# Four layers in one program: the third layer's context turned for the fourth, fillings, one round of sums, early keys, and three engines' programs without loops

## The chip, the cores and the metric

The kernel runs on one core of a Trainium2 chip, as one program with its own instruction streams for TensorE (PE), VectorE (DVE), ScalarE (ACT), GpSimd (POOL) and SyncE (SP, which only issues transfers). The metric is the time of one execution on the device in microseconds (us).

## The reference

Eight batches of 56 rows of 128 numbers pass through four layers. Each layer is an attention of these rows over a context of 1500 x 128 numbers per batch, with 16 heads, and a feed-forward part. Cut to what matters here:

```python
ctx, x: (8, 1500, 128), (8, 56, 128)
x = x + L0_xattn(LN(x), ctx, ctx)           # softmax(q k^T) v, heads of 8
x = x + L0_ffn(LN(x))                       # a recurrence over the 8 batches
x = x + L1_xattn(LN(x), ctx, ctx, mask)     # the same with a mask
x = x + L1_ffn(LN(x))                       # 2 of 8 experts
# third layer: only the 32 largest scores of a row count
scores = einsum('bhqa,bhka->bhqk', q, k) * SCALE
cutoff = top_k(scores, 32)[0][..., -1:]
w = softmax(where(scores >= cutoff, scores, -inf))
x = x + einsum('bhqk,bhka->bhqa', w, v)
x = x + L2_ffn(LN(x))                       # 2 of 8 experts and a shared one
# fourth layer: heads of 64, keys and values of LN(ctx) and of LN(x) itself
kv = concatenate([LN(ctx), LN(x)], axis=1) @ Wkv
x = x + softmax(q k^T) v @ Wo
x = x + L3_ffn(LN(x))
```

## The kernel before

One function, `megakernel`, holds a program for each engine; the order in each is written out by hand, and the engines meet through semaphores (`stand` waits for a count and moves it on). The profile shows its stages one after the other: the first layer's attention (43 to 356 us), the recurrence (356 to 391), the second layer's attention (397 to 687), its experts (690 to 764), the third layer's attention (770 to 1406, its end to 1426), its experts (to 1470), the fourth layer's attention (1480 to 1914) and a last product.

*Second layer* (`rows_pe`, `rows_act`, `rows_dve`). A step takes 1500 scores of 112 rows (L832), transposes the exponentials of an earlier step (L848) and weighs the values with them (L866). Keys and values of the next batch are made in the same steps, an "item" at a time: `kt` (L791, a third of the keys) or `v` (L796, a part of the values). The table `SLOTS` says which step has which item. Items of the first batch are also made in the recurrence (`value_piece`, for its first three steps); its later steps have a 224-column product there that nobody reads (L1369).

*Third layer* (`top_pe`, `top_act`, `top_dve`, and `weights` of GpSimd). There are 56 tiles, seven for each batch; step j of a batch is its tile j. A tile is 128 rows (head and query) of 1500 scores. TensorE makes the scores (`scores`, L1188), three tiles ahead. ScalarE copies the first half out of PSUM (`SUB`, L1735), since VectorE forms two halves of pairwise larger and smaller values (L2243, L2247), and copies all scores (`ST`, L1744). VectorE finds the 32nd largest value by rounds of MAX8 (L2211) and MATCH_REPLACE8 (L2215) and writes it to `limit` (L2275). GpSimd sets the scores below it to zero and multiplies by the exponentials (L670, L674); TensorE transposes the weights (L1202) and weighs the values (L1214). For each batch there are also products for the keys from the transposed context `CT` (`keys`, L1171), the folding of two weight matrices for the fourth layer (`fold_weights`, L1155 and L1156), and the sum over heads (`add_heads`, L1247), which VectorE adds to the rows (`add`, L2309).

*Fourth layer* (`unit_pe`, `unit_act`, `unit_dve`, `add_exponentials` of GpSimd). A unit is half the heads of a batch: 448 columns (head and query). In a slot TensorE weighs the values of the unit before (L1007, three parts) and makes this unit's scores, transposed, in 13 chunks of 125 context rows (L973). ScalarE copies the chunks out (L1632), VectorE keeps a running maximum (L2079, L2076) and joins it (L2084). TensorE transposes the maximum (`maxima_turn`, L987), VectorE reduces it (L2098) and puts it on a diagonal (L2090), and TensorE spreads it over the partitions (`maxima_spread`, L994), so that VectorE can subtract it from the scores (L2106) and ScalarE take the exponentials. GpSimd adds chunks 0 to 3 and 4 to 7 of the exponentials (L719) into `EA`; TensorE sums `EA`, then chunks 8 to 11, over the partitions (`sums`, L1023, two rounds). In every other slot TensorE transposes the next batch's normalized context, which serves as its keys (`prepare`, L968, 12 transposes), ScalarE copies that out (L1626), and GpSimd copies the context as values (L712).

`fill(n)` issues n products of 128x448 that nobody reads. In the stages with steps or units the first and last batches are written straight and those between run in a loop (`Fori`).

Of the kernel before, what the change touches and what calls it, by code (L numbers as in the profile page):

```python
# [17 lines left out]
T = NB * NQ  # L18
# [44 lines left out]
class Items:  # L63


    def __init__(self, layer):
        self.order = [SLOTS[layer][at] for at in sorted(SLOTS[layer])]
        self.prep = [w for w in self.order if w[0] not in FINISH]
        self.slots = SLOTS[layer]
# [21 lines left out]
    def at(self, b, j, half):  # L91

        what = self.slots.get((j, half))
# [15 lines left out]
def plan():  # L109

    return (("xt", 0), ("xt", 1), ("xt", 2), ("xt", 3)), CH + 1
# [5 lines left out]
def per_turn():  # L117

    late, chunks = plan()
    n = 4 * chunks + 2 * len(late)  # L120
    assert n % 3 == 0
    return n


def ahead():

    late, chunks = plan()
    return len(late) + chunks + 2 * chunks + len(late)
# [18 lines left out]
class Ring:  # L147
# [5 lines left out]
    def next(self):  # L153

        self.k += 1
        return (self.skip + self.k - 1) % 3, self.base + self.k

# [14 lines left out]
def megakernel(nc, A, scratch, normal, out):  # L172
    ctx = ExitStack()
    with ctx:
# [77 lines left out]
        QB = sb("QB", [D, NH, 2, HQ])  # L252
        QP = sb("QP", [D, 2, NH * NQ])
# [103 lines left out]
        def prologue_bank(layer, p):  # L357

            at = (((0, 1, 2, 3, 0, 1, 3, 4, 5, 3), (0, 1, 2, 3, 2, 3, 2)))[layer][p]
# [18 lines left out]
        def _(sp):  # L378
# [82 lines left out]
            keep(NB - 1)  # L461
            context(0, NAT[:, :, :], "nat_in2")
            weights3(0)
            with sp.Fori(1, NB) as b:
                stand(sp, S("nat_used2"), b + PRIME)
                context(b, NAT[:, :, :], "nat_in2")
                stand(sp, S("k_ps2"), 3 * b + PRIME)
                transposed(b, CT[:, :], "ct_in2")
                weights3(b)
            sp.wait_ge(S("nat_used2"), NB + PRIME)  # L470
            with sp.Fori(0, NB) as b:
                stand(sp, S("v3_ready"), 4 * b + PRIME)
                stand(sp, S("xt_made"), b + PRIME)
                sp.dma_start(NAT[:, :, :], normal[bass.ds(b, 1), :, :, :].rearrange("a p c d -> p (a c) d"))\
                  .then_inc(S("nat_in3"), 16)
# [6 lines left out]
            sp.wait_ge(S("ct_saved"), 16 * NB + 16)  # L482
# [3 lines left out]
        def _(pool):  # L486
# [8 lines left out]
            for name in ("nat_used0", "nat_used2", "v3_ready", "xt_made", "k_ps2", "w3_turned", "w3_folded", "scores_out",  # L495
# [43 lines left out]
            def queries(layer):  # L539
# [23 lines left out]
                pool.wait_ge(S("hm4_made"), 1)  # L563
# [54 lines left out]
            pool.wait_ge(S("mask_made"), 1)  # L618
# [72 lines left out]
            for k in range(NT, 2 * NT):  # L691
# [1795 lines left out]
```

## Time and profile before

| | |
|---|---|
| three runs | 1920.19, 1924.92, 1928.04 us; median 1924.92 |
| profiled execution | 1924.66 us, its span 1922.9 us |
| instructions | 33144 |
| busy, share of the span | TensorE 85%, weight loads 49%, VectorE 71%, ScalarE 54%, GpSimd 37% |
| transfers | 62.31 MB, mean 32 GB/s |

A busy share is a mean over stages in which different engines are the limit; the stretches below show it by stage. Weight loads overlap the products. In the table of stretches a line gives the stretch, its length, for PE, weight loads, DVE, ACT and POOL the busy time and the number of records, and then the granted clock, the share of the DMA engines and GB/s. "Granted clock" is the share of TensorE's full clock that it was given.

### The profile page before, as it was taken

What the parts mean: (1) busy time and instruction counts of PE and PEld (TensorE: products, weight loads), DVE (VectorE), ACT (ScalarE), POOL (GpSimd) and SP (SyncE); (2) the same over time, 40 slices, a digit from 0 to 9 for tenths busy, and PEclk for the clock granted to TensorE, in tenths of its full rate; (3) what the DMA queues carried; (4) which work ended last, traced back from release to release, by engine and by line L of the source; (5) the groups of instructions that cost most, each with busy time, mean ns of one, the idle gap of its engine ahead of it and who ended that gap; (6) DMA issues with size and microseconds to landing.
All of it is one profiled execution on the core that took longest, in us unless ns stands there. A gap on an engine that the chain in (4) does not pass through costs nothing.

```text
span 1922.9 us, 33144 instructions
## 1 busy us (share of the span) xinstructions
PE 1633.7 (85%) x11300; PEld 951.0 (49%) x11300; DVE 1372.3 (71%) x2330; ACT 1030.3 (54%) x1523; POOL 714.0 (37%) x336
## 2 busy tenths in 40 slices
PE   5999999889999998577676776776769999999998
PEld 3666666646666666233333433343346444444443
DVE  3666666356555622999999999999933777677765
ACT  3555666456666652455554555554544655455542
POOL 3000031044244201476666666666631332222321
PEclk9999999999999998788887888888769999999999
DMA  3100024002211201101011010110000000000000
GB/s 107 47 36 32 35 75 125 17 33 74 73 48 54 80 1 52 32 1 38 6 33 38 0 38 4 34 38 0 22 1 1 32 17 17 16 12 5 15 0 5
DMA packets 20753, 62.31 MB, mean 32 GB/s; under 512 B 3421, under 2 KB 10638, under 8 KB 20656
## 3 DMA queue, kind: packets, MB, share of 16 engines
q1 hardware_dynamic: 17632, 53.50, 8.2%
q0 software_dynamic: 3024, 7.60, 1.5%
q8 instruction: 50, 0.82, 0.2%
q14 instruction: 47, 0.39, 0.1%
HBM read 48.57 MB, written 12.52 MB: 32 GB/s over the span
## 4 chain that ended last, share of the span: by engine, by line
PE 61%; issue 15%; DVE 14%; ACT 5%; DMA 2%; DVEq 1%; POOL 1%; SPq 1%; ACTq 0%; POOLq 0%
PE TR L848 9%; PE PS L973 8%; PE PS L832 7%; PE PS L1188 5%; DVE m L2211 5%; PE PO L866 4%; PE PM L1007 4%; PE PO L1007 4%; PE PS L796 3%; DVE VV L2215 2%; PE TR L1404 2%; PE PS L791 2%; DVE ACC L2215 2%; DMA CT<-ctx_transposed 2%; PE PS L1395 2%
## 5 line engine op out<-in xcount | busy, mean ns | idle before, releaser
L1188 PE MATMUL PS<-KTT,QP 128*128 128x500 f32 x336 | 242.9, 882 | 137.2 <-ACT ST L1744 118.9
L670 POOL TENSOR_SCALAR ST<-ST,limit 128x1500 f32<-128x1500 f32 x56 | 227.7, 4065 | 209.7 <-DVE limit L2275 209.7
L848 PE MATMUL TR<-ident,ST 112*125 112x112 f32 x1536 | 220.8, 280 | 1.6 <-issue 0.8
L848 PEld LDWEIGHTS TR<-ident,ST 112*125 112x125 f32 x1536 | 192.6, 190 | 59.2 <-issue 57.4
L1547 ACT ACTIVATE ST<-TR 125x448 f32<-125x448 f32 x256 | 138.6, 542 | 149.6 <-PE TR L848 149.6
L1188 PEld LDWEIGHTS PS<-KTT,QP 128*128 128x128 f32 x336 | 90.1, 284 | 259.5 <-issue 147.9
L2211 DVE MAX8 m<-VV 128x8 f32<-128x750 f32 x224 | 202.8, 926 | 0.0
L1538 ACT ACTIVATE ST<-ST,least_r 112x1500 f32<-112x1500 f32 x128 | 196.7, 1537 | 5.4 <-DVE least_r L1943 5.4
L1632 ACT ACTIVATE ST<-PS 125x448 f32<-125x448 f32 (+1 forms) x208 | 112.3, 542 | 155.1 <-PE PS L973 154.8
L674 POOL TENSOR_TENSOR ST<-ST 128x1500 f32<-128x1500 f32 x56 | 188.6, 3369 | 15.6 <-POOL ST L670 15.6
L542 POOL TENSOR_TENSOR QP<-ACC,hm 128x672 f32<-128x672 f32 x15 | 19.6, 1306 | 461.2 <-PE PS L832 356.9
L973 PE MATMUL PS<-QP,KTT 128*125 128x448 f32 (+1 forms) x416 | 172.0, 549 | 4.2 <-ACT ST L1632 3.4
L1943 DVE CUSTOM_DVE_ANT_1 ST<-PS,none 112x1500 f32<-112x1500 f32 x64 | 110.1, 1720 | 68.3 <-PE PS L832 67.1
L1943 DVE CUSTOM_DVE_ANT_0 ST<-PS,MM 112x1500 f32<-112x1500 f32 x64 | 110.1, 1720 | 64.0 <-PE PS L832 64.0
L719 POOL TENSOR_TENSOR mats<-ST 125x1792 f32<-125x1792 f32 x16 | 65.8, 4115 | 234.0 <-ACT ST L1637 234.0
L832 PE MATMUL PS<-KTT,QP 32*112 32x500 f32 x768 | 142.7, 630 | 3.2 <-DVE least_r L1943 2.3
L1955 DVE COPY ST<-TR 125x448 f32<-125x448 f32 x128 | 79.7, 623 | 87.4 <-PE TR L848 86.3
L2215 DVE MATCH_REPLACE8 VV<-m,VV 128x750 f32<-128x750 f32 x140 | 128.9, 924 | 0.9 <-issue 0.9
L1735 ACT ACTIVATE SUB<-PS 128x750 f32<-128x750 f32 x56 | 44.6, 797 | 158.2 <-PE PS L1188 158.2
L866 PE MATMUL PO<-ST,VV 125*17 125x112 f32 x3072 | 123.5, 263 | 0.0
L1202 PEld LDWEIGHTS TR<-ident,ST 128*125 128x125 f32 x672 | 94.3, 203 | 53.4 <-issue 41.1
L1792 ACT ACTIVATE ST<-TR 125x512 f32<-125x512 f32 x168 | 94.3, 597 | 47.9 <-PE TR L1202 47.6
(347 smaller groups left out, 3026.2 us busy)
## 6 DMA issues: line engine op xcount, KB each, us to landing
NAT<-in_ctx SPq DMA_DIRECT2D x20, 750.0 KB
CT<-ctx_transposed SPq DMA_DIRECT2D x12, 750.0 KB, 10.8
ctx_transposed<-CT SPq DMA_DIRECT2D x8, 750.0 KB, 3.3
ctx_normal<-NAT SPq DMA_DIRECT2D x8, 750.0 KB
NAT<-ctx_normal SPq DMA_DIRECT2D x8, 750.0 KB
big<-in_L_ffn_W POOLq DMA_DIRECT2D x2, 2048.0 KB, 13.0
ST<-in_ctx SPq DMA_DIRECT2D x4, 750.0 KB
ST<-ctx_transposed SPq DMA_DIRECT2D x4, 750.0 KB, 4.2
```

The costliest lines, as they stand in the source:

```text
L670: pool.tensor_scalar(P[:, k % 2, :], SC[:, k % 2, :], limit[:, k % 2:k % 2 + 1], None, ALU.is_ge).then_inc(S("reached"), 1)
L674: pool.tensor_tensor(P[:, k % 2, :], P[:, k % 2, :], E[:, :], ALU.mult).then_inc(S("p_ready2"), 1)
L832: mm = pe.matmul(PS[0:PAIR, n, 0:500], QP[rows_, par, at:at + PAIR], KTT[rows_, par, n * 500:(n + 1) * 500], start=True, stop=True)
L848: mm = pe.transpose(TR[0:CK, (k + r) % 2, m * PAIR:(m + 1) * PAIR], RP[0:PAIR, k % RING, c * CK:(c + 1) * CK], ident[0:PAIR, 0:PAIR])
L866: mm = pe.matmul(PO[QUAD * m:QUAD * m + VW, 0:PAIR], VP[0:CK, par, 4 * r + m, j, :], PR[0:CK, k % 2, 4 * r + m, :], start=(r == 0), stop=( ...
L973: pe.matmul(o, KTT[:, par, c * CK:c * CK + size(c)], QP[:, par, half * UNIT:(half + 1) * UNIT], start=True, stop=True).then_inc(made, 1)
L1007: mm = pe.matmul(o[:, 0:UNIT], V3[0:size(c), par, c, :], SU[0:size(c), up, c, :], start=(c == 0), stop=(c == chunks - 1))
L1188: mm = pe.matmul(PS[:, n, 0:500], QP[:, par, 128 * j:128 * j + 128], KTT[:, par, n * 500:(n + 1) * 500], start=True, stop=True)
L1538: act.activation(RP[0:PAIR, k % RING, :], RP[0:PAIR, k % RING, :], ACT.Exp, scale=-1.0, bias=least_r[:, k % RING:k % RING + 1]).then_inc(S ...
L1943: dve.tensor_tensor_reduce(out=RP[0:PAIR, k % RING, :].rearrange("p (n x) -> p n x", n=ROLLS), in0=PS[0:PAIR, 0:ROLLS, 0:500], in1=mask, s ...
L2211: return mark(dve.max(into[:, 8 * r:8 * r + 8], of))
L2215: return mark(dve.match_replace(out=of, in_to_replace=found[:, 8 * r:8 * r + 8], in_values=of, imm_value=LOWEST))
```

## The change

- **Context turned in the third layer.** `turn_context` transposes the normalized context of batch b on TensorE in three groups of four (one at step 1, two at step 5), ScalarE copies it to `TURNED`, and SP writes it to the scratch in DRAM. In the fourth layer SP loads keys and values from there straight into their places; `prepare` and GpSimd's copy of the values are gone. SP's order in the third layer is new: the context is loaded twice for each batch (as it is, then normalized), and the transposed context of batch b + 2 leaves at the end of step 5 of batch b.
- **Fillings.** In the third layer two products that nobody reads stand ahead of each tile's scores, after the wait for VectorE's pairs, and two at the end of each step.
- **The end of the third layer.** VectorE makes the weights of the last two tiles itself, in one instruction each. The last folding goes to another bank and stands after the last head groups. `add` moves from step 6 to step 5.
- **One round of sums.** VectorE adds chunks 8 to 11 of the exponentials into `EA` at the end of a slot; `sums` has four products, behind the next slot's fourth score chunk.
- **Early keys.** Seven items of the second layer's second batch are made in the recurrence (five in place of the 224-column product) and just after it, and leave the first batch's steps.
- **No loops.** The programs of TensorE, VectorE and ScalarE are written out; GpSimd and SP keep loops.

```diff
     def at(self, b, j, half):
+        if self.layer == 1 and isinstance(b, int) and b == 0:
+            return None
...
+            def third(b):
+                normal_in(b)
+                weights3(b)
+                stand(sp, S("k_ps2"), turned_before(b, 2) + 1 + PRIME)
+                if not (isinstance(b, int) and b == NB - 1):
+                    context(b + 1, NAT[:, :, :], "nat_in2")
...
+            with sp.Fori(0, NB - 2) as b:
+                third(b)
+                transposed(b + 2, CT[:, :], "ct_in2")
+                keep_turned(b)
...
-                pool.tensor_copy(V3[0:CK, par, 0:CH, :], NAT[:, :, :]).then_inc(S("v3_ready"), 1)
...
-                with pe.Fori(0, NB // 2 - 1) as i:
+                for i in range(0, NB // 2 - 1):
...
-                    if p == 0 and not (isinstance(u, int) and u == UNITS - 1):
-                        sums(u, up)
...
                 def sums(u, up):
                     stand(pe, S("sums_out3"), u + PRIME)
-                    stand(pe, S("added3"), u + 1)
-                    for r in range(2):
-                        for m in range(4):
-                            e = EA[:, m, :] if r == 0 else SU[0:CK, up, 8 + m, :]
-                            mm = pe.matmul(PS[QUAD * m:QUAD * m + 1, 3, 0:UNIT], ones[0:CK, 0:1], e,
-                                           start=(r == 0), stop=(r == 1))
+                    stand(pe, S("joined3"), u + 1)
+                    for m in range(4):
+                        mm = pe.matmul(PS[QUAD * m:QUAD * m + 1, 3, 0:UNIT], ones[0:CK, 0:1], EA[:, m, :],
+                                       start=True, stop=True)
...
                         scores(2)
                         scores(3)
+                        if not first:
+                            sums(u - 1, (s - 1) % 2)
...
-                    if prep and s % 2 == 0:
-                        prepare(ring, b + 1)
...
+                def turn_context(b, n):
...
+                    for m in range(4):
+                        mm = pe.transpose(PS[:, 3, m * CK:(m + 1) * CK], NAT[:, 4 * n + m, :], ident[0:CK, 0:CK])
+                    mm.then_inc(S("k_ps2"), 1)
...
                         pe.wait_ge(S("pairs_made2"), g)
+                        if not (isinstance(g, int) and g < 3):
+                            fill(2, TR[:, k % 2, 0:T])
                         pe.wait_ge(S("scores_out"), g + PRIME)
...
+                    if j in (1, 5):
+                        turn_context(b, j // 5)
                     weigh(i, k)
+                    if j == 5:
+                        turn_context(b, 2)
...
+                    if not (isinstance(g, int) and g + 4 >= TILES):
+                        fill(2, TR[:, (k + 1) % 2, 0:T])
...
-                fold_weights(NB - 1)
                 add_groups(NB // 2 - 1, 2 * NT - 1)
-                pe.wait_ge(S("w3_saved"), NB)
+                fold_weights(NB - 1, 2)
...
-                if t < 3:
-                    value_piece(t)
-                else:
-                    pe.matmul(PS[:, 3, 0:2 * PAIR], ident[:, :], ones[:, 0:1].to_broadcast([128, 2 * PAIR]),
-                              start=True, stop=True)
+                value_piece(t)
...
-            ln_pe(2, XN, 6)
+            value_piece(NB)
+            value_piece(NB + 1)
+            ln_pe(2, XN, 4)
...
                     if not last:
                         join_max((s + 1) % 2, running)
+                    stand(dve, S("added3"), u + 1)
+                    dve.tensor_tensor(EA, EA, SU[0:CK, s % 2, 8:12, :], ALU.add).then_inc(S("joined3"), 1)
...
-                    elif tail and j == 6:
+                    elif tail and j == 5:
                         between = [None, None, lambda: add(b - 1, i, (k // NT + 1) % 2)]
...
+                        if isinstance(g, int) and g >= TILES - 2:
...
+                            dve.scalar_tensor_tensor(P[:, at, :], SC[:, at, :], limit[:, at:at + 1], E[:, :],
+                                                     ALU.is_ge, ALU.mult).then_inc(S("p_ready2"), 1)
```

TensorE in the fourth layer, one slot of the last batch before the change (L987 transposes the maxima, `DG` is the diagonal, `mats` is `EA`):

```order
L1007 MATMUL PM<-ST,VV 128x448 x4
L1023 MATMUL PS<-mats,ones 1x448 x4
L1023 MATMUL PS<-ST,ones 1x448 x4
L987 MATMUL TR<-ident,ACC 112x125 x4
L973 MATMUL PS<-QP,KTT 125x448 x2
L994 MATMUL TR<-DG,ones 125x448
L973 MATMUL PS<-QP,KTT 125x448 x2
L1030 MATMUL TR<-SUB,pick 128x448
L1007 MATMUL PM<-ST,VV 128x448 x4
L973 MATMUL PS<-QP,KTT 125x448 x4
L1007 MATMUL PM<-ST,VV 128x448 x5
```

The same slot after the change (L1057 weighs, L1036 transposes the maxima, L1021 makes scores, L1043 spreads):

```order
L1057 MATMUL PO<-ST,VV 128x448 x4
L1036 MATMUL TR<-ident,ACC 112x125 x4
L1021 MATMUL PS<-QP,KTT 125x448 x2
L1043 MATMUL TR<-DG,ones 125x448
L1021 MATMUL PS<-QP,KTT 125x448 x2
L1069 MATMUL PS<-mats,ones 1x448 x4
L1076 MATMUL TR<-SUB,pick 128x448
L1057 MATMUL PO<-ST,VV 128x448 x4
L1021 MATMUL PS<-QP,KTT 125x448 x4
L1057 MATMUL PO<-ST,VV 128x448 x5
```

The eight products of the two rounds stood ahead of the transposes of the maxima; four now stand behind the fourth score chunk.

VectorE in the same slot before, from the last subtraction of the maximum (L2110) to the column maximum of the next unit:

```order
L2110 TENSOR_TENSOR ST<-ST,TR 56x448
L2071 TENSOR_TENSOR ACC<-ST 125x896
L2079 TENSOR_TENSOR ACC<-ACC,ST 125x896 x4
L2076 TENSOR_TENSOR ACC<-ACC,ST 56x448
L2084 TENSOR_TENSOR ACC<-ACC 125x448
L2098 TENSOR_REDUCE rmx<-TR 112x4
```

And after:

```order
L2181 TENSOR_TENSOR ST<-ST,TR 56x448
L2142 TENSOR_TENSOR ACC<-ST 125x896
L2150 TENSOR_TENSOR ACC<-ACC,ST 125x896 x4
L2147 TENSOR_TENSOR ACC<-ACC,ST 56x448
L2155 TENSOR_TENSOR ACC<-ACC 125x448
L2234 TENSOR_TENSOR mats<-mats,ST 125x1792
L2169 TENSOR_REDUCE rmx<-TR 112x4
```

The addition (L2234) stands between the joined maximum and the column maximum.

TensorE in the third layer, step 5 of a batch, before (L1188 scores, L1202 and L1214 the weighing; REGISTER_ALU rows are the loop's address arithmetic):

```order
L1188 MATMUL PS<-KTT,QP 128x500 x3
L1200 REGISTER_ALU
L1202 MATMUL TR<-ident,ST 125x128 x4
L1200 REGISTER_ALU
L1202 MATMUL TR<-ident,ST 125x128 x4
L1238 MATMUL PM<-stack,LT 128x27
L1211 REGISTER_ALU
L1214 MATMUL PO<-ST,VV 27x128 x4
L1202 MATMUL TR<-ident,ST 125x128 x4
L1211 REGISTER_ALU
L1214 MATMUL PO<-ST,VV 27x128 x4
L1211 REGISTER_ALU
```

And after (L817 fillings, L1245 scores, L1226 turns the context, L1259 and L1271 the weighing):

```order
L817 MATMUL TR<-ones,ident 128x448 x4
L1245 MATMUL PS<-KTT,QP 128x500 x3
L1226 MATMUL PS<-ident,NAT 128x125 x4
L1259 MATMUL TR<-ident,ST 125x128 x8
L1295 MATMUL PM<-stack,LT 128x27
L1271 MATMUL PO<-ST,VV 27x128 x4
L1259 MATMUL TR<-ident,ST 125x128 x4
L1271 MATMUL PO<-ST,VV 27x128 x8
L1226 MATMUL PS<-ident,NAT 128x125 x4
L817 MATMUL TR<-ones,ident 128x448 x4
```

Four fillings stand ahead of each tile's scores, with the wait for VectorE's pairs between the second and the third, and two groups of turns stand around the weighing; the address rows are gone.

## Rows read from the trace of the kernel before

**Rows 1.** Table of two stretches, each engine's busy time and granted clock.

```profile
770.00:1406.00 636.00, 442.40 (x2597) 240.44 (x2597) 617.55 (x1090) 329.39 (x441) 418.76 (x116) 0.82 0.07 22
1526.00:1883.00 357.00, 357.00 (x1238) 166.44 (x1230) 260.01 (x211) 191.51 (x276) 99.20 (x52) 1.00 0.03 13
```

**Rows 2.** Chain that ended last, fourth layer: start us, us, what.

```profile
1575.55 0.57 PE TR L987 x4
...
1599.70 0.57 PE TR L987 x4
...
1600.27 1.51 PE PS L973 x4
...
1619.04 1.58 PE PS L968 x12
...
1625.34 0.57 PE TR L987 x4
```

**Rows 3.** In time, fourth layer, a unit in straight code: start, us, instruction.

```profile
1879.93 0.62 DVE L2084 TENSOR_TENSOR ACC<-ACC 125x448 f32<-125x448 f32 x1
...
1881.49 0.93 PE L1023 MATMUL PS<-mats,ones 125*1 125x448 f32 x8
...
1883.11 0.64 PE L987 MATMUL TR<-ident,ACC 125*112 125x125 f32 x4
...
1883.78 0.68 DVE L2098 TENSOR_REDUCE rmx<-TR 112x4 f32<-112x500 f32 x1 [3.23 <-PE TR L987]
...
1885.17 1.02 PE L994 MATMUL TR<-DG,ones 112*125 112x448 f32 x2 [1.43 <-DVE DG L2090]
```

**Rows 4.** Durations of one line: ns least/median/most, first and last start, form.

```profile
L2106 DVE TENSOR_TENSOR ST<-ST,TR x45: 2008/2012/2022, 1529.5 to 1893.6; 125x1792 f32<-125x1792 f32 x45
...
L719 POOL TENSOR_TENSOR mats<-ST x16: 3988/3995/5092, 1515.0 to 1892.1; 125x1792 f32<-125x1792 f32 x16
```

**Rows 5.** Waits, third layer: who <- for whom: us in total, times, longest.

```profile
DVE VV L2243 <- ACT SUB L1735: 14.2, 10, 5.7
...
DVE ACC L2243 <- ACT SUB L1735: 5.5, 7, 1.7
...
DVE ACC L2215 <- issue: 2.2, 2, 1.1
```

**Rows 6.** In time, third layer, two steps.

```profile
904.97 2.78 PE L1188 MATMUL PS<-KTT,QP 128*128 128x500 f32 x6 [0.42 <-ACT ST L1744]
...
907.01 0.17 DVE L2275 TENSOR_REDUCE limit<-least 128x1 f32<-128x17 f32 x1
...
916.23 4.40 PE L1188 MATMUL PS<-KTT,QP 128*128 128x500 f32 x6 [3.48 <-ACT KTT L1719]
...
917.72 0.17 DVE L2275 TENSOR_REDUCE limit<-least 128x1 f32<-128x17 f32 x1
...
920.57 0.91 PE L1247 MATMUL PS<-ZS,same 128*56 128x32 f32 x14
```

**Rows 7.** In time, the end of the third layer's attention.

```profile
1406.14 0.17 DVE L2275 TENSOR_REDUCE limit<-least 128x1 f32<-128x17 f32 x1
...
1414.26 2.07 PE L1202 MATMUL TR<-ident,ST 128*125 128x128 f32 x8 [2.81 <-POOL ST L674]
```

**Rows 8.** In time, TensorE, second layer's attention: scores that begin a step.

```profile
420.03 1.10 PE L832 MATMUL PS<-KTT,QP 32*112 32x500 f32 x6
...
424.34 1.10 PE L832 MATMUL PS<-KTT,QP 32*112 32x500 f32 x6
...
655.37 1.10 PE L832 MATMUL PS<-KTT,QP 32*112 32x500 f32 x6
...
659.01 1.10 PE L832 MATMUL PS<-KTT,QP 32*112 32x500 f32 x6
```

**Rows 9.** In time, VectorE in the recurrence: an instruction that begins a step.

```profile
371.24 0.22 DVE L2349 TENSOR_TENSOR gtmp<-gates,cst 128x56 f32<-128x56 f32 x1 [2.17 <-ACT gates L1838]
...
373.61 0.22 DVE L2349 TENSOR_TENSOR gtmp<-gates,cst 128x56 f32<-128x56 f32 x1 [1.77 <-ACT gates L1838]
```

More of the change, by code:

```diff
@@ L125, in ahead @@
 def ahead():
-    late, chunks = plan()
-    return len(late) + chunks + 2 * chunks + len(late)
+    return 3 * CHUNKS + SKIPPED
 class Count:
@@ L477, in _ @@
+            with sp.Fori(1, NB // 2) as i:
+                for par in range(2):
+                    b = 2 * i + par
+                    stand(sp, S("weighed3"), 2 * b - 3 + WEIGHED)
+                    stand(sp, S("keys_in3"), 16 * b)
+                    keys3(b, par)
+                    stand(sp, S("weighed3"), 2 * b - 2 + WEIGHED)
+                    stand(sp, S("values_in3"), 16 * b)
+                    values3(b, par)
             for h in range(2):
@@ L898, in piece @@
                 def piece(p, after):
-                    prepare(prologue_bank(layer, p), 0, 0, 0, items.prep[p], after)
+                    n = len(items.prep)
+                    prepare(prologue_bank(layer, p), p // n, p // n, 0, items.prep[p % n], after)
                 if start == "early":
@@ L1102, in slot @@
                     scores(9)
-                    for c in range(10, chunks):
+                    for c in range(10, CH):
                         scores(c)
-                    if prep and s % 2 == 0:
-                        prepare(ring, b + 1)
+                    scores(CH, SKIPPED if prep and s % 2 == 0 else 0)
                 ring = Ring(0, 0)
-                prepare(ring, 0)
-                ln_pe(6, XN, 1)
+                ln_pe(6, XN, 4)
                 ln_pe(7, XN2, 2)
@@ L1126, in unit_pe @@
                 assert n0 == ahead()
-                with pe.Fori(0, NB // 2 - 1) as i:
+                for i in range(0, NB // 2 - 1):
                     ring = Ring(i * turn + n0, n0)
@@ L1271, in top_pe @@
                     step(0, k)
-                with pe.Fori(0, NB // 2 - 1) as i:
+                for i in range(0, NB // 2 - 1):
                     for k in range(NT, 3 * NT):
@@ L1600, in rows_act @@
                     step(0, k)
-                with act.Fori(0, NB // 2 - 1) as i:
+                for i in range(0, NB // 2 - 1):
                     for k in range(TILES_B, 3 * TILES_B):
@@ L1673, in slot @@
                         sums_out()
+                    if not first and not last:
+                        act.wait_ge(S("joined3"), u)
                     copies(range(8, chunks))
-                    if prep and s % 2 == 0:
-                        prepare(ring, b + 1, par)
                 ring = Ring(0, 0)
                 std_act(6)
-                prepare(ring, 0, 0)
                 turned_act(6)
@@ L1704, in unit_act @@
                 assert n0 == ahead()
-                with act.Fori(0, NB // 2 - 1) as i:
+                for i in range(0, NB // 2 - 1):
                     ring = Ring(i * turn + n0, n0)
@@ L1812, in top_act @@
                     step(0, k)
-                with act.Fori(0, NB // 2 - 1) as i:
+                for i in range(0, NB // 2 - 1):
                     for k in range(NT, 3 * NT):
@@ L2037, in rows_dve @@
                 base = n[0] + cnt.k
-                with dve.Fori(0, NB // 2 - 1) as i:
+                for i in range(0, NB // 2 - 1):
                     cnt = Count(i * marks + base)
@@ L2314, in top_dve @@
                 base = n[0]
-                with dve.Fori(0, NB // 2 - 1) as i:
+                for i in range(0, NB // 2 - 1):
                     k = 0
```

203 lines of the change are left out of this document (118 added, 85 removed).

## The prediction

> **What bounds the kernel now.** I read the table of stretches first, then the chain that ended last, then the waits of the one stage in which TensorE is not the bound, and last the rows in time around each edit.
>
> The table [rows 1] splits the two largest stages. In the third layer's attention (770 to 1406 us) VectorE is busy 617.55 of 636 us, and TensorE 442.40 at a granted clock of 0.82: VectorE is the bound, and TensorE works with pauses. In the fourth layer's attention (1526 to 1883) TensorE is busy all 357.00 us at full clock, VectorE 260.01. So an instruction taken from TensorE counts in the fourth layer in full, and in the third layer only what VectorE waits for counts. The chain says the same [rows 2]: it runs down TensorE's queue without a gap, and from one unit's transposes of the maxima to the next, 1575.55 to 1599.70, are 24.15 us; where the 12 transposes of `prepare` stand in the unit (1619.04), it is 1599.70 to 1625.34, 25.64.
>
> The sum is made against the profiled execution, 1924.66 us (span 1922.9 and 1.76 around it), which lies 0.26 below the median of 1924.92. The three runs spread over 7.85 us, so 0.5%, 9.6 us, is about what a measurement can tell from no change.
>
> **Fourth layer.** *Transposes gone.* Keys and values now arrive by DMA in their final place. A unit with `prepare` is 25.64 - 24.15 = 1.49 us longer [rows 2]. There are seven such units (the eighth `prepare` stands in the prologue; I count it as nothing): 7 x 1.49 = 10.4 us gained. The new DMAs are issued over a unit, 24 us, ahead of their use and move what the old ones moved, so I charge them nothing; were that cover gone, one transfer would be exposed for each batch, which falls under the first rival's size.
>
> *One round of sums.* The two rounds on TensorE start at 1881.49 and end where the transposes of the maxima start, 1883.11 [rows 3]: 1.62 us, so 0.81 a round. Fifteen units: 12.2 us gained.
>
> *What the addition costs.* VectorE now adds 125x1792 elements after it has joined the maxima and ahead of the column maximum. The nearest row is its 125x1792 pass of 2.01 us [rows 4]. The joined maximum ends at 1879.93 + 0.62 = 1880.55, the addition then at 1882.6. From the column maximum to TensorE's spread it takes 1885.17 - 1883.78 = 1.39 [rows 3], so the spread can start at 1883.95. TensorE, with no sums ahead, starts its transposes of the maxima at 1881.49, is done with them after 0.57 and with the two score chunks behind them after another 1.51 [rows 2], at 1883.57. It would wait 0.38, with a semaphore's passage 0.4, in each unit: 15 x 0.4 = 6 us lost. What stands behind the spread on TensorE (chunks 2 and 3, the sums, the weighing) moves with it. From below the cost is nothing (if VectorE joins 0.4 earlier), from above the pass takes as long as GpSimd's of the same size, 4.00 us [rows 4], and the wait is 2.4. I take 0.4, since VectorE's own row is the nearest. Fourth layer: 10.4 + 12.2 - 6 = 16.6 us gained.
>
> Here a rule speaks against the reading. The Trainium skill, Perfetto Trace Analysis, section Identifying the Most-Contended Engine, says that the busy share of matmuls is a poor measure of how close TensorE is to its limit, and that the share of weight loads should be used. By that rule 166.44 us of loads in 357 would leave TensorE half idle, and what is taken from it might bring nothing. The 1.49 us that a unit with `prepare` is longer speaks against it, and the sum goes by that.
>
> **Third layer.** VectorE's step is 917.72 - 907.01 = 10.71 us [rows 6]. In the stage it waits for ScalarE's copies of the scores 14.2 + 5.5 = 19.7 us in 17 pieces [rows 5]. The two longest, 5.7 and 1.7, I put to the stage's start and leave; 12.3 remain. Their source is TensorE's clock: the same six score passes took 2.78 us at 904.97 and 4.40 at 916.23 [rows 6], after a pause of some us. The fillings keep TensorE busy. Four a tile, each 1.51 / 2 = 0.75 us [rows 2], make 3.0. TensorE's work in the stage is 442.40 us at 0.82, at full clock 363, or 6.5 a tile; with the fillings 9.5 of VectorE's 10.71, and the 12 turns of a batch, about 1.5 us over seven tiles, add 0.2. It fits, with 1 us over, though not in each tile, since keys, folds and head sums bunch. I take two thirds of the 12.3: 8.2 gained; bounds 0 and 12.3.
>
> VectorE's loop ends: 2.2 us in two waits with no releaser [rows 5], gone with the loop: 2.2 gained. `add` in step 5 in place of 6 now comes soon after TensorE's sum of heads, which starts at 920.57 and takes 0.91 [rows 6]. Waiting there costs nothing at best and 7 x 0.91 = 6.4 at worst; I take 2 lost, near a third, because TensorE is to be earlier. Behind that wait stands VectorE's own next search, so it counts in full.
>
> The end: from the last limit, 1406.14 + 0.17 = 1406.31, to TensorE's transposes at 1414.26 are 7.95 us of GpSimd [rows 7], which is two weights of a tile one after the other. VectorE now does the last two tiles in one pass each, 2.01 x 1500 / 1792 = 1.68 by size, both ahead of TensorE: 7.95 - 3.36 = 4.6, less 0.2 for semaphores, 4.4 gained. If the pass went at GpSimd's pace the gain would be nothing.
>
> Third layer: 8.2 + 2.2 - 2 + 4.4 = 12.8 gained. The turning of the context itself lies on TensorE, ScalarE and SP's queue; none of them is the bound here. SP has three transfers more for each batch (the context once more, the turned one out, and later the keys), all issued a step or more ahead of the engine that waits for them; the transposed context of batch b + 2 now leaves at the end of step 5 of batch b, behind them in the queue. If the turning or these made TensorE late it would be part of the second rival.
>
> **Second layer.** Seven items leave the first batch. A step with a value item is 424.34 - 420.03 = 4.31 us, one without 659.01 - 655.37 = 3.64 [rows 8]: 0.67 each; I take the key items, which are no shorter, at the same: 4.7 gained. Five items now stand in the recurrence where a dummy stood. The idle time of VectorE ahead of a step was 2.17 after a piece and 1.77 after a dummy [rows 9]: 5 x 0.40 = 2.0 lost. The other two replace fillings. Net 2.7.
>
> **Loops unrolled.** Beyond the 2.2 counted I charge nothing: units and steps written straight are as long as those of the loop. The Trainium skill, Runtime: NRT & Kernel Launch, section Instruction fetch mechanics, says that the sequencer streams sequential code in blocks ahead of need and that a taken branch out of its window costs a fetch; the 1.1 us waits at the loop ends agree.
>
> **Sum.** 16.6 + 12.8 + 2.7 = 32.1 us; 1924.66 - 32.1 = 1892.6.
>
> **The rivals.**
> A. The addition stalls TensorE longer, because it waits for GpSimd's partial sum or is slowed while GpSimd works. For it: GpSimd's pass takes 4.00 against 2.01 [rows 4]. Against it: GpSimd's pass starts early in the unit. At 1 us more in each unit 15 us are lost: 1908; at 2 us more 1923. Chance 0.13.
>
> B. The fillings hold TensorE past VectorE's step. It decides when TensorE's mean work per tile exceeds 10.71, that is 1.0 above my estimate. Then the 8.2 are not gained, and at 0.4 over in 52 tiles 20.8 are lost: 1892.6 + 29 = 1922. For it: extras bunch, and the fillings wait in the queue ahead of real work. Against it: VectorE needs the scores only later in its step. Chance 0.09.
>
> C, on the other side. Straight code must be fetched, and a fetch that isn't hidden stops an engine. The price is at most what a loop end shows, 1.1 us [rows 5]. At 32.1 / 1.1 = 29 exposed fetches on the bounding engine the gain is gone, at 38 it is slower by over 0.5%: some 1935. Against it: the steps at 655.37 and the unit at 1881.49, both straight code, show no such gap [rows 3, 8]. Chance 0.08.
>
> D. TensorE's queue is not the limit of the fourth layer (the skill's rule above), so its 16.6 are not gained: 1909. The 1.49 us of `prepare` speak against it. Chance 0.04.
>
> **How the numbers follow.** The forecast's own case has 0.66, with its own range 1879 (no stall in the fourth layer, 6.0; all waits gone, 4.1; no late `add`, 2.0; rest unpriced) to 1905. The low end is 1875, for the terms counted as nothing; the high end 1915 takes in A's middle and D, and leaves B and C out. Faster by over 0.5% (below about 1915): 0.66, D, and most of A, 0.82 and a little of B, together 0.84. Within 0.5%: the rest of A and most of B, 0.08. Slower: C, 0.08.
>
> **What the profile after would show.** The unit of the fourth layer 24.15 - 0.81 + 0.4 = 23.74 us from transposes to transposes, alike in all units but those that project; VectorE's addition near 2.0; TensorE idle about 0.4 ahead of the spread. In the third layer a granted clock near 1, score passes near 2.78, waits for the copies of the scores under 4 us plus the start; the step still 10.71. The second layer's first batch in 3.64 a step. The forecast is wrong if TensorE waits over 1 us ahead of the spread, if VectorE's step grows past 10.8, or if waits with no releaser appear in straight code.

## The result

The changed kernel takes 1892.2 us (median of four runs, 1888.77 to 1893.43), the kernel before 1922.74 beside it (four runs); the ratio is 0.9835, with a 95% interval of 0.9808 to 0.9862. The forecast was 1892.6. The total agrees, but not by the way that was worked out: the steps of the third layer gave a quarter of their forecast, and the second layer twice its own.

The profiled execution of the changed kernel is its shortest run, 1888.77 us with a span of 1887.1, so 35.9 us under the profiled one of before, where the medians differ by 30.5. The table says where they lie, between marks that both traces have (start of the instruction named, us):

| mark | before | after | gained up to it from the mark above |
|---|---|---|---|
| last `add` of the first layer (VectorE) | 355.81 | 350.11 | 5.7 |
| first scores of the second layer taken (VectorE) | 398.70 | 393.08 | -0.1 |
| first limit of the third layer | 786.38 | 775.20 | 5.6 |
| last limit of the third layer | 1406.14 | 1392.98 | 2.0 |
| first transposes of the maxima, fourth layer | 1501.67 | 1481.40 | 7.1 |
| last transposes of the maxima | 1883.11 | 1847.65 | 15.2 |
| end of the span | 1922.9 | 1887.1 | 0.3 |

Of the first 5.7, 5.0 lie ahead of the first `add` of the first layer: it starts at 109.56 before and 104.58 after, and in the nine profiles of the changed kernel and of those made from it below, whose first layer has the same code, anywhere from 104.36 to 110.10. The change cannot be credited with them. From the first `add` to the last are 246.25 us before and 245.24 to 245.68 in the nine; this layer's programs were written out too, and the 0.7 may come from that, which no run shows alone. Without the 5.0 about 31 us are left, as the medians show.

### The profile page after: what moved, and what is told of

Its sections match the earlier page's. It is cut to its first block, busy times and chain, and to the rows that moved or that the text cites. A ratio compares the mean times of both kernels' runs of the same rounds, so it can differ in the third digit from the quotient of the medians.

```text
span 1887.1 us, 31033 instructions
## 1 busy us (share of the span) xinstructions
PE 1706.1 (90%) x11584; PEld 991.3 (53%) x11584; DVE 1392.4 (74%) x2345; ACT 1032.0 (55%) x1518; POOL 687.5 (36%) x324
## 3 DMA queue, kind: packets, MB, share of 16 engines
q1 hardware_dynamic: 20976, 71.94, 11.2%
## 4 chain that ended last, share of the span: by engine, by line
PE 53%; DVE 21%; issue 13%; POOL 6%; ACT 5%; SPq 0%; DMA 0%; DVEq 0%; POOLq 0%; ACTq 0%
PE TR L905 9%; PE PS L889 7%; PE PS L1021 6%; DVE m L2283 5%; PE PO L923 4%; POOL ST L728 3%; PE PM L1057 3%; POOL ST L732 3%; PE PS L853 3%; DVE VV L2287 3%; DVE ACC L2287 2%; PE PO L1057 2%; DVE ST L2014 2%; PE TR L1467 2%; PE TR L817 2%
## 5 line engine op out<-in xcount | busy, mean ns | idle before, releaser
L728 POOL TENSOR_SCALAR ST<-ST,limit 128x1500 f32<-128x1500 f32 x54 | 219.5, 4065 | 201.9 <-DVE limit L2347 201.9
L817 PE MATMUL TR<-ones,ident 128*128 128x448 f32 x434 | 198.2, 588 | 39.3 <-DVE VV L2319 32.0
L732 POOL TENSOR_TENSOR ST<-ST 128x1500 f32<-128x1500 f32 x54 | 181.7, 3365 | 15.1 <-POOL ST L728 14.8
L1021 PE MATMUL PS<-QP,KTT 128*125 128x448 f32 (+1 forms) x416 | 173.0, 552 | 4.2 <-ACT ST L1689 3.4
L1245 PE MATMUL PS<-KTT,QP 128*128 128x500 f32 x336 | 161.3, 618 | 9.5 <-ACT ST L1809 9.5
L817 PEld LDWEIGHTS TR<-ones,ident 128*128 128x128 f32 x434 | 79.8, 198 | 131.0 <-issue 68.7
L1809 ACT ACTIVATE ST<-PS 128x1500 f32<-128x1500 f32 x56 | 79.5, 1420 | 123.6 <-DVE VV L2319 123.6
## 6 DMA issues: line engine op xcount, KB each, us to landing
CT<-ctx_transposed SPq DMA_DIRECT2D x12, 750.0 KB, 10.8
```

What stands on the lines that cost most here:

```text
L728: pool.tensor_scalar(P[:, k % 2, :], SC[:, k % 2, :], limit[:, k % 2:k % 2 + 1], None, ALU.is_ge).then_inc(S("reached"), 1)
L732: pool.tensor_tensor(P[:, k % 2, :], P[:, k % 2, :], E[:, :], ALU.mult).then_inc(S("p_ready2"), 1)
L817: pe.matmul(o, ident[:, :], ones[:, 0:1].to_broadcast([128, T]), start=True, stop=True)
L1021: pe.matmul(o, KTT[:, par, c * CK:c * CK + size(c)], QP[:, par, half * UNIT:(half + 1) * UNIT], start=True, stop=True).then_inc(made, 1 + ...
L1245: mm = pe.matmul(PS[:, n, 0:500], QP[:, par, 128 * j:128 * j + 128], KTT[:, par, n * 500:(n + 1) * 500], start=True, stop=True)
```

## The profile after

The table of stretches, as in [rows 1]: the third layer, and the middle of the fourth.

```profile
770.00:1406.00 636.00, 553.08 (x3211) 307.13 (x3212) 612.99 (x1088) 345.81 (x476) 411.13 (x114) 0.95 0.12 39
1495.00:1847.00 352.00, 346.93 (x1063) 159.26 (x1062) 285.60 (x232) 187.02 (x259) 94.42 (x48) 1.00 0.08 27
```

In the third layer TensorE is now busy 553 us at a granted clock of 0.95 (442 at 0.82 before, in the same stretch of time; the stage now ends 13 us sooner): the fillings are there and the clock stays near its upper level. In the fourth layer TensorE has pauses, 5 us in 352, and VectorE is busier.

The fourth layer in time, a unit of the changed kernel, beside [rows 3]. L2155 joins the maxima, L2234 is the addition, L1036 transposes the maxima, L2169 reduces them, L1043 spreads, L1069 is the one round of sums.

```profile
1551.21 0.59 PE L1036 MATMUL TR<-ident,ACC 125*112 125x125 f32 x4
...
1573.58 0.62 DVE L2155 TENSOR_TENSOR ACC<-ACC 125x448 f32<-125x448 f32 x1
1574.12 2.02 DVE L2234 TENSOR_TENSOR mats<-mats,ST 125x1792 f32<-125x1792 f32 x1
1575.04 0.59 PE L1036 MATMUL TR<-ident,ACC 125*112 125x125 f32 x4
1575.47 1.67 PE L1021 MATMUL PS<-QP,KTT 128*125 128x448 f32 x4
1576.05 0.67 DVE L2169 TENSOR_REDUCE rmx<-TR 112x4 f32<-112x500 f32 x1
...
1577.44 1.02 PE L1043 MATMUL TR<-DG,ones 112*125 112x448 f32 x2 [0.30 <-DVE DG L2161]
1578.29 1.67 PE L1021 MATMUL PS<-QP,KTT 128*125 128x448 f32 x4
1579.89 0.56 PE L1069 MATMUL PS<-mats,ones 125*1 125x448 f32 x4
```

The unit is 1575.04 - 1551.21 = 23.83 us, where 23.74 was forecast, and it is the same with and without what used to be `prepare`: of the 15 distances, 11 are 23.8 to 24.0, the three with a projection 27.3, and the first is 21.98. The addition takes 2.02 us, as its nearest row said. The spread starts 1577.44 - 1575.04 = 2.40 us after the transposes; 0.57 + 1.51 = 2.08 is what the transposes and the two score chunks take when nothing is waited for [rows 2].

The waits of VectorE in the third layer, between the first and the last limit; columns as in [rows 5]. The view has this one line for VectorE and no other:

```profile
DVE X L2389 <- PE PS L1307: 12.9, 6, 3.3
```

The waits for the score copies are gone without a rest, and so are those at the loop's ends. In their place VectorE waits 12.9 us in `add` (L2389) for TensorE's sum of heads (L1307). Step 4 and 5 of a batch, beside [rows 6] (L817 fillings, L1245 scores):

```profile
904.26 3.10 PE L817 MATMUL TR<-ones,ident 128*128 128x448 f32 x4 [1.89 <-ACT KTT L1776]
905.78 0.17 DVE L2347 TENSOR_REDUCE limit<-least 128x1 f32<-128x17 f32 x1
907.16 3.06 PE L1245 MATMUL PS<-KTT,QP 128*128 128x500 f32 x6
910.15 0.91 PE L1307 MATMUL PS<-ZS,same 128*56 128x32 f32 x14
911.09 0.28 DVE L2389 TENSOR_TENSOR X<-PS,X 56x128 f32<-56x128 f32 x1 [3.28 <-PE PS L1307]
```

The reader sees the price of the fillings: 3.10 us of them stand at 904.26, ahead of the scores, and the sum of heads stands behind the scores. Here it starts 4.37 us after the limit (905.78); before, in the same batch, it was 2.85 after (920.57 - 917.72). This is one of the two worst of the six batches with a wait, each 3.28 us, in which the granted clock stood at 0.68 (903 to 907.2 us) and 0.63 (1221 to 1224.7) ahead of the scores. In the other four the fillings take 1.75 us, the sum starts 2.68 us after the limit and VectorE waits 1.59. Before, the six sums started 1.22 and 2.75 to 2.85 us after the limit in turn, but `add` came a step later and didn't wait.

The end of the third layer, beside [rows 7]:

```profile
1392.98 0.17 DVE L2347 TENSOR_REDUCE limit<-least 128x1 f32<-128x17 f32 x1
1393.19 1.78 DVE L2355 SCALAR_TENSOR_TENSOR ST<-ST,limit 128x1500 f32<-128x1500 f32 x1
1395.02 2.07 PE L1259 MATMUL TR<-ident,ST 128*125 128x128 f32 x8 [1.01 <-DVE ST L2355]
...
1405.05 0.29 DVE L2389 TENSOR_TENSOR X<-PS,X 56x128 f32<-56x128 f32 x1 [1.94 <-PE PS L1307]
```

From the last limit to TensorE's transposes are 2.04 us instead of 8.12, and from there to the last `add` 10.03 instead of 11.50.

## The experiments

Theory 1 after the result: the fillings did free VectorE of its waits for the scores, and the changed kernel gave that back at `add`, because the sum of heads now stands behind the fillings. In the fourth layer the addition costs the wait that was forecast. All eight kernels are the changed kernel with the edit shown. "The stage" is the distance from the first to the last limit of the third layer, 619.76 us before and 617.78 in the changed kernel. Two of the kernels below have the changed kernel's code in this layer, and their profiles show how far it varies: 614.31 us with 9.5 at `add` (two rounds), 617.11 with 11.2 (late keys). What differs is how many of the six waits at `add` are the long ones of 3.28 us: two in the changed kernel, none and one there.

**Sum of heads first.**

```diff
+                    if j == 4 and not (isinstance(b, int) and b == 0):
+                        add_heads(b - 1, HQ * ((k // NT + 1) % 2))
                     if not (isinstance(g, int) and g + 3 >= TILES):
                         scores(i, k + 3)
-                    if j == 4 and not (isinstance(b, int) and b == 0):
-                        add_heads(b - 1, HQ * ((k // NT + 1) % 2))
```

> The sum of heads (add_heads) stands ahead of the three score products of step 4 instead of behind them; nothing else changes. Theory 1 (VectorE's new wait at `add`, 12.9 us in 6 pieces in the third layer, is there because TensorE reaches the sum of heads behind four fillings and the scores): the sum of heads starts about 4 us sooner, the wait falls below 1 us, the steps of 14.3 and 12.8 us become 10.7, and the time falls by 11 to 13 us against the changed kernel, to about 1880. Rival (the wait only moves: the scores start 0.9 us later and VectorE waits for their copy instead): the waits for the score copies rise by as much, the time stays at 1892.

Measured: 1884.03 us (five runs), a ratio to the kernel before of 0.9806 (0.9785 to 0.9827), so some 6 us under the changed kernel by the ratios, 8 by the medians, where 11 to 13 were expected; the stage 612.0. In time, step 4 of the same batch:

```profile
906.91 1.27 PE L1307 MATMUL PS<-ZS,same 128*56 128x32 f32 x14 [1.93 <-ACT KTT L1776]
908.11 2.98 PE L817 MATMUL TR<-ones,ident 128*128 128x448 f32 x4
910.33 0.27 DVE L2389 TENSOR_TENSOR X<-PS,X 56x128 f32<-56x128 f32 x1
910.93 2.68 PE L1245 MATMUL PS<-KTT,QP 128*128 128x500 f32 x6
...
914.48 0.94 DVE L2315 TENSOR_TENSOR VV<-PS,SUB 128x750 f32<-128x750 f32 x1 [1.28 <-ACT SUB L1800]
```

`add` no longer waits; but the scores, behind sum and fillings, come late, and VectorE waits 3.8 + 3.0 = 6.8 us for their copies. Theory and rival were both right in part: the wait at `add` came from the order on TensorE, and half of it or more (6.8 of 12.9, or of 9.5 to 11.2 in the two other profiles) moves to the next place.

**No fillings.**

```diff
-                        if not (isinstance(g, int) and g < 3):
-                            fill(2, TR[:, k % 2, 0:T])
...
-                    if not (isinstance(g, int) and g + 4 >= TILES):
-                        fill(2, TR[:, (k + 1) % 2, 0:T])
```

> The fillings in the third layer are left out; the rest is the changed kernel. Theory 1 (TensorE's clock made VectorE wait for the score copies): the granted clock of the stage falls from 0.95 to about 0.82, the six score passes take 4.4 instead of 2.7 to 3.1 us, and VectorE's waits for the copies come back, some 10 to 12 us beside the stage's start; what is lost at `add` may shrink, because the sum of heads no longer stands behind fillings; time 1892 to 1902. Rival (those waits came from the late transposed context, for which TensorE waited 16.3 us before, and which now leaves a step earlier): the copies stay without waits at the low clock, `add` waits less, and the time falls to about 1882.

Measured: 1891.91 us, against 1892.2 with them; the stage 618.34. VectorE's waits between the limits:

```profile
DVE ACC L2311 <- ACT SUB L1796: 6.7, 7, 1.7
DVE VV L2311 <- ACT SUB L1796: 5.0, 6, 1.7
DVE X L2385 <- PE PS L1305: 0.2, 1, 0.2
```

The one batch in which `add` (L2385) still waits; L1243 makes the scores, L1305 is the sum of heads:

```profile
911.91 2.75 PE L1243 MATMUL PS<-KTT,QP 128*128 128x500 f32 x6 [0.72 <-ACT KTT L1772]
913.32 0.17 DVE L2343 TENSOR_REDUCE limit<-least 128x1 f32<-128x17 f32 x1
914.59 0.91 PE L1305 MATMUL PS<-ZS,same 128*56 128x32 f32 x14
915.53 0.28 DVE L2385 TENSOR_TENSOR X<-PS,X 56x128 f32<-56x128 f32 x1 [0.18 <-PE PS L1305]
```

The sum starts 1.27 us after the limit here and 1.16 or 1.17 in the other five batches. The granted clock of the stage is 0.83, the six score passes take 4.1 to 5.3 us in most tiles, and the waits for the score copies are 11.7 us; at `add` VectorE waits 0.2 with `add` in step 5 all the same. The transposed context still leaves a step earlier, so its lateness was not the cause of those waits; they come and go with the fillings and the clock. And the fillings as placed are worth nothing here: they turn 11.7 us of one wait into 12.9 of another.

**`add` back in step 6.**

```diff
-                    elif tail and j == 5:
+                    elif tail and j == 6:
```

> VectorE's `add` goes back from step 5 to step 6. Theory 1: the sum of heads is long done by then, VectorE's 12.9 us at `add` are gone; but TensorE's second group of turns in step 5 waits until `add` has read the bank, so TensorE stands still for most of a step in each of six batches; with three tiles of scores made ahead that costs VectorE little: time about 1880 to 1886. Rival (VectorE falls behind because TensorE's pause makes the next scores late): waits for the score copies of 1 to 5 us a batch, time 1890 to 1910.

Measured: 1883.32 us (four runs), ratio 0.9806 (0.9782 to 0.9830); the stage 606.1, 11.7 less. With the bank held longer TensorE's turns wait, and VectorE's waits for score copies are 1.4 us in all; but in the last batch no further scores are in hand:

```profile
1383.18 0.17 DVE L2347 TENSOR_REDUCE limit<-least 128x1 f32<-128x17 f32 x1
1385.08 0.28 DVE L2389 TENSOR_TENSOR X<-PS,X 56x128 f32<-56x128 f32 x1
1385.41 0.89 PE L1226 MATMUL PS<-ident,NAT 125*128 125x125 f32 x3 [10.01 <-DVE X L2389]
```

TensorE stands 10.01 us ahead of the turn, with two tiles still to weigh behind it, and the end of the layer, from the last limit to the last `add`, takes 17.4 us instead of 12.1 (VectorE waits 13.4 us in one piece, 7.3 in the changed kernel). So the move to step 5 was of use in one of the seven batches in which the stage has an `add`, and cost in six.

**Two rounds.**

```diff
-                    stand(pe, S("joined3"), u + 1)
-                    for m in range(4):
-                        mm = pe.matmul(PS[QUAD * m:QUAD * m + 1, 3, 0:UNIT], ones[0:CK, 0:1], EA[:, m, :],
-                                       start=True, stop=True)
+                    stand(pe, S("added3"), u + 1)
+                    for r in range(2):
+                        for m in range(4):
+                            e = EA[:, m, :] if r == 0 else SU[0:CK, up, 8 + m, :]
+                            mm = pe.matmul(PS[QUAD * m:QUAD * m + 1, 3, 0:UNIT], ones[0:CK, 0:1], e,
+                                           start=(r == 0), stop=(r == 1))
...
-                    dve.tensor_tensor(EA, EA, SU[0:CK, s % 2, 8:12, :], ALU.add).then_inc(S("joined3"), 1)
```

> The second round of sums is back on TensorE (chunks 8 to 11), at its new place behind the fourth score chunk, and VectorE's addition is gone. Theory 1 (a round costs 0.81 us of TensorE, the addition 0.49 us of TensorE's waiting ahead of the spread): a unit is 23.83 - 0.49 + 0.81 = 24.15 us, TensorE doesn't wait for the spread, the fourth layer is 5 us longer. Rival (the unit's length is set elsewhere, for instance by VectorE's chain): the unit stays at 23.83 or gets shorter.

```profile
1549.91 0.59 PE L1036 MATMUL TR<-ident,ACC 125*112 125x125 f32 x4
1550.34 1.67 PE L1021 MATMUL PS<-QP,KTT 128*125 128x448 f32 x4
1551.93 1.02 PE L1043 MATMUL TR<-DG,ones 112*125 112x448 f32 x2
1552.78 1.67 PE L1021 MATMUL PS<-QP,KTT 128*125 128x448 f32 x4
1554.38 0.93 PE L1071 MATMUL PS<-mats,ones 125*1 125x448 f32 x8
1555.13 0.94 PE L1071 MATMUL PS<-ST,ones 125*1 125x448 f32 x8
1556.00 1.02 PE L1078 MATMUL TR<-SUB,pick 128*128 128x448 f32 x2
...
1574.12 0.59 PE L1036 MATMUL TR<-ident,ACC 125*112 125x125 f32 x4
```

One profile. The unit is 24.21 us, 0.38 above the changed kernel's; the first transposes to the last 370.66 instead of 366.25. The spread comes 2.02 us after the transposes, without a wait, and the second round takes 1556.00 - 1555.13 = 0.87. So the edit of the change is worth 0.38 a unit net: a round of 0.75 (1555.13 - 1554.38) to 0.87 against a wait of 0.38 (2.40 - 2.02) to 0.49.

**Both faults mended.** This kernel follows from the runs above and asks whether a better version is there.

```diff
-                    elif tail and j == 5:
+                    elif tail and j == (5 if isinstance(b, int) and b == NB - 1 else 6):
...
-                    for c in range(10):
+                    for c in range(8):
+                        maxima(c)
+                    stand(dve, S("added3"), u + 1)
+                    dve.tensor_tensor(EA, EA, SU[0:CK, s % 2, 8:12, :], ALU.add).then_inc(S("joined3"), 1)
+                    for c in range(8, 10):
                         maxima(c)
...
                         join_max((s + 1) % 2, running)
-                    stand(dve, S("added3"), u + 1)
-                    dve.tensor_tensor(EA, EA, SU[0:CK, s % 2, 8:12, :], ALU.add).then_inc(S("joined3"), 1)
```

> Two edits on the changed kernel, in different stages. VectorE's `add` stands in step 6 for all batches but the last, where it stays in step 5; and in the fourth layer VectorE's addition of chunks 8 to 11 stands ahead of the maxima of chunks 8 and 9, where VectorE waits 2.2 us for ScalarE, instead of behind the joined maximum. Theory 1: in the third layer the first limit to the last take 606 us as with step 6 everywhere, and the 10.0 us for which TensorE stood in the last batch are gone, so the end takes 12 us again, not 18; in the fourth layer TensorE no longer waits 0.4 to 0.5 us ahead of the spread, the unit is 23.83 - 0.45 = 23.4 us, 6 to 7 us less in the stage. Time 1892 - 12 - 6.5 = 1870 to 1877. Rival (the addition in the middle makes the joined maximum late, which TensorE needs for its transposes): the unit stays at 23.8 or grows, time 1878 to 1884.

Measured: 1877.09 us (five runs), ratio 0.9763 (0.9744 to 0.9781), the fastest kernel here. The stage is 605.5 and the wait at the end 7.1 us again, as forecast. The fourth layer is another matter:

```profile
1560.31 2.77 DVE L2228 TENSOR_TENSOR mats<-mats,ST 125x1792 f32<-125x1792 f32 x1 [1.13 <-POOL mats L779]
...
1566.03 0.63 DVE L2155 TENSOR_TENSOR ACC<-ACC 125x448 f32<-125x448 f32 x1
1566.71 0.64 PE L1036 MATMUL TR<-ident,ACC 125*112 125x125 f32 x4 [0.31 <-DVE ACC L2155]
1567.39 0.68 DVE L2169 TENSOR_REDUCE rmx<-TR 112x4 f32<-112x500 f32 x1 [0.73 <-PE TR L1036]
1568.79 1.02 PE L1043 MATMUL TR<-DG,ones 112*125 112x448 f32 x2
```

The spread comes 2.08 us after the transposes, without a wait; but the addition now waits 1.13 us for GpSimd's part, takes 2.77 in this unit (2.02 in the next), and the joined maximum is late for the transposes. Units are 23.5 and 23.9 in turn, the first two 1.6 longer than in the changed kernel, and the distance from the first transposes to the last is 366.14 against 366.25. So the fourth layer gained nothing by it, as the rival had it for the stage. Of the 14 to 15 us under the changed kernel, by ratios or medians, about 12 are the third layer's.

**The same without fillings.** The edit is the second and the fifth together.

> The same two edits, and the third layer's fillings left out. Theory 1 (the fillings do take VectorE's waits for the score copies away, 11 to 12 us, which the changed kernel gave back at `add`): without them, and with `add` out of the way, those waits of 11 to 12 us stand again and the first limit to the last take 617 to 618 us, 11 to 12 more than with them. Rival (with `add` in step 6 the rest has slack enough): 606 to 610 us.

One profile: the stage is 614.9, against 605.5 with fillings, and VectorE waits 5.6 + 3.4 = 9.0 us for the score copies, against 0.7. So fillings are worth 9 us once nothing behind them is waited for, somewhat under the 11 to 12 expected.

**VectorE's loop back in the third layer.**

```diff
-                for i in range(0, NB // 2 - 1):
+                with dve.Fori(0, NB // 2 - 1) as i:
```

> VectorE's program of the third layer runs in its loop again, the rest is the changed kernel. Theory 1 (what the loop cost were the waits at its ends): two waits of 1.1 us and some of 0.3 us without a releaser come back, 2.2 to 3.1 us; the step stays 10.70 us. Rival (the waits at `add` cover the loop's ends, since VectorE waits there for TensorE anyway): the stage is not longer by more than 1 us.

```profile
DVE X L2389 <- PE PS L1307: 11.9, 6, 3.4
DVE ACC L2287 <- issue: 3.2, 2, 1.6
```

One profile: the stage is 620.28, 2.5 longer. The two waits at the loop's ends are back, with 1.6 us each. At `add` one of the six waits is a long one, where the changed kernel's profile has two; beside late keys, which has one as well, the stage is 3.2 longer, as much as the two waits. So the waits at `add` are not seen to cover them.

**Late keys.**

```diff
-        if self.layer == 1 and isinstance(b, int) and b == 0:
-            return None
...
-                value_piece(t)
+                if t < 3:
+                    value_piece(t)
+                else:
+                    pe.matmul(PS[:, 3, 0:2 * PAIR], ident[:, :], ones[:, 0:1].to_broadcast([128, 2 * PAIR]),
+                              start=True, stop=True)
...
-            value_piece(NB)
-            value_piece(NB + 1)
-            ln_pe(2, XN, 4)
+            ln_pe(2, XN, 6)
```

> The early keys are undone: the seven items of the second layer's second batch are back in the first batch's steps, and the recurrence has its unread products in its last steps. Theory 1 (an item costs 0.67 us for a value and 0.84 for a key in the second layer and nothing in the recurrence): the second layer is longer by 3 x 0.84 + 4 x 0.67 = 5.2 us, the recurrence's steps stay 2.37 us, of which one may again be 2.76 as in the kernel before. Rival (an item costs 0.4 us in the recurrence): the recurrence's last five steps are shorter by 0.4 each than with the items.

One profile, 1899.79 us. From the first scores taken in the second layer to the first limit of the third are 388.03 us, in the changed kernel 382.12: 5.9 (the seven other kernels with early keys have 381.37 to 382.42). The recurrence's steps are 2.37 us in both, with a piece and with an unread product; the one step of 2.76 stands in neither.

## Why the prediction was right or wrong

**Fourth layer: the mechanism and nearly the size.** 16.6 us forecast, 15.2 measured. The units with `prepare` became equal to the others. That keys and values from DRAM are the reason is read from this; the turning was not undone alone. A round was taken at 0.81 and a wait at 0.40, so 0.41 less for each unit and 23.74 in all; it is 23.83, 0.32 less than the 24.15 of before, and 15 times the difference is the 1.4 that is missing. Putting the second round back shows 0.38 net. Work taken from TensorE's queue shortened the units, by 1.8 us where `prepare` stood and by 0.32 elsewhere, so rival D is out. The Trainium skill (Perfetto Trace Analysis, section Identifying the Most-Contended Engine) takes the share of weight loads, beside the rate of work reached, as the measure of how near TensorE is to its limit. That share, 166.44 of 357 us [rows 1], does not tell what an edit is worth here.

**Third layer, the steps: wrong.** The step of the sum that failed is the price of `add` in step 5, "2 lost, because TensorE is to be earlier", with 6.4 as the worst. It was 12.9, and 9.5 and 11.2 in the two other profiles with this code. The argument had TensorE early because its scores get shorter, and took the sum's own 0.91 us for the longest wait; what counts is when the sum starts and when VectorE comes for it. VectorE comes 2.0 us after the limit of the step (1.95 to 2.06 before, a step later). The sum of heads starts 1.16 to 1.27 us after the limit without fillings, so that it ends as VectorE comes and the wait is 0.2 us in all. The fillings, which I had costed by the share of TensorE's time alone, stand ahead of it in the same queue: with them it starts 2.68 or 4.37 us after the limit, and VectorE waits 1.6 or 3.3. With `add` in step 6 the wait is gone too. So it took both edits: fillings ahead of the sum, and its reader a step sooner. One of the signs that the forecast named for being wrong came with it: most of VectorE's steps take 10.70 us as before, but these six take 12.6 to 14.3, over the 10.8 that it named. That the fillings end the waits for the score copies was right, and under-sized: all 12.3 went, not 8.2. The loop's ends gave their 2.2, and small waits without a releaser another 0.9. From the first to the last limit 2.0 us were gained, or 3.8 without VectorE's pass over the tile before last (1.78), which the forecast counted with the end; the terms said 8.4. Of the difference of 4.6, 10.9 were lost at `add`, 4.1 and 0.9 came back in the other two waits, and 1.3 I cannot place.

**Rival B** had the right place, work in the queue behind the fillings, but not the mechanism that came: TensorE didn't exceed VectorE's step on the mean, one product was late for one reader, and the loss was bounded by that, not 29 us.

**Third layer, the end: under-sized.** From the last limit to the transposes 6.1 us less, with the 1.78 taken off, makes 4.3, as forecast (4.4). From there to the last `add` another 1.5 were gained, which the sum left out; the folding that was moved behind the head groups lies in that stretch, but was not tried alone, nor were VectorE's two weights. From the last `add` to the fourth layer's first transposes 0.4 were lost.

**Second layer: under-sized.** 2.7 forecast, 5.5 measured (5.6 and -0.1). The seven items gave 5.9 by the run that puts them back, 4.7 was forecast with keys at the price of values. The 2.0 that I charged in the recurrence do not exist: the 0.40 longer wait in [rows 9] stood in one step of one profile, and I took it for the price of a piece.

**Straight code** cost VectorE next to nothing (rival C): between the limits no wait without a releaser is left in the changed kernel, and the loop put back brings two of 1.6 us. The small ones of 0.3 us are not shown to be the loop's: the profile of late keys, with the same straight program in this layer, has four of them, 1.2 us.

So the sum agreed with the measured time by luck, because errors of both signs met: 10.9 us too little loss at `add` and 1.4 too much gain in the fourth layer, against 4.1 too little gain at the score copies, 2.8 in the second layer, 1.5 at the end and some small ones. The profile taken alone would have hidden that again: 5.0 us of its gain lie ahead of the first layer's first `add`, where profiles of the same code differ by as much.

## What to carry to other kernels

Work that only keeps TensorE's clock up is not free merely because TensorE has time on the mean: look at each product that stands behind it in the queue, and at who reads that product how soon. When an edit moves a reader earlier and another puts work ahead of its writer, cost the two together, from the same limit, in the order of the program. And check a sum stage by stage even where the total comes out: here the mended version, 14 to 15 us faster, was found only in the stage where the forecast had failed.

## What the runs showed of the hardware

The granted clock of the third layer follows the fillings: 0.82 before and 0.83 in the two runs without them, 0.95 to 0.98 with them, and the six score passes of a tile take 4.1 to 5.3 us in most tiles without fillings and 2.7 to 3.1 in most tiles with them. It still falls at places: ahead of the two longest waits at `add` it stood at 0.68 and 0.63, and four fillings took 3.1 us instead of 1.75. The end of a loop cost VectorE 1.1 us in the kernel before and 1.6 in the changed kernel with its loop put back. VectorE's addition of 125x1792 elements took 2.02 us in the changed kernel; in the kernel with both faults mended it took 2.77 in just the three units in which GpSimd's copy of 128x896 (0.92 us) ran at the same time, and 2.01 to 2.03 in the others. The start of a program varies: the first layer's first `add` came between 104.36 and 110.10 us in nine profiles of the same code.
